# Local attention in units of two query blocks by all sixteen heads, in quarters of the matmul array

### What does this kernel compute?

```python
H, WIN = 16, 64                      # 16 heads of 8 features
qkv = (x @ Wqkv.T + bqkv).reshape(B, S, 3, H, d).transpose(2, 0, 3, 1, 4)
...
scores = jnp.einsum('bhncd,bhnld->bhncl', qc, kb) / np.sqrt(d)
scores = jnp.where(band, scores, -jnp.inf)       # query i sees keys i-32 .. i+31
attn = jax.nn.softmax(scores, axis=-1)
o = jnp.einsum('bhncl,bhnld->bhncd', attn, vb).reshape(B, H, S, d)
o = o.transpose(0, 2, 1, 3).reshape(B, S, D)
return o @ Wout.T + bout
```

### Which lines change?

A unit is now 2 blocks by all 16 heads. Queries are not stored and loaded any more: ScalarE writes them four times, each time masked (scale 0 or 1 by partition) so that only one head of each group of four is left. Row quarter g of the array (32 rows, four heads of features) gives the scores of its four heads by 32 queries, fp32, each quarter into a PSUM bank of its own; one mask instruction takes all eight pieces. Turned probabilities are now the moving side: values of 32 features are the stationary side, and each group of heads writes to a column quarter (32 output partitions). A second set of matmuls with a matrix of ones writes the sums to the same partitions, repeated. The output so comes transposed, with all four head positions; the projection uses four copies of the output weights, each with the other heads' rows zero, and adds them up. Folding and keeping are gone.

```diff
-    BB = 4
-    UB = 2 * BB
-    GU = HG * NB // UB
+    UB = 2
+    GU = NB // UB
     NU = NSEQ * GU
...
+                for h in range(2) if name == "q" else range(2, HG):
+                    x = eng.activation(qm[s % 2][:, :, h, :], X, ACT.Identity, bias=b_own[:, h:h + 1], scale=own[:, h:h + 1])
...
+        def scores(eng, u):
...
+            if u >= 1:
+                eng.wait_ge(sm_done.sem, sm_done.at(u - 1))
+            for i in range(UB):
+                b = v * UB + i
+                for g, rows in enumerate(quarter):
+                    at = g * SEQ + i * HALF
+                    x = eng.matmul(quad[:, at:at + KW], qm[s % 2][rows, b, :, :].rearrange("p h q -> p (h q)"), kT[s % 2][rows, b * QB:b * QB + KW], start=True, stop=True)
...
+            eng.scalar_tensor_tensor(sc[u % 4][:], quad[:].rearrange("p (r k) -> p r k", k=HALF)[:, :, 0:KW], scale,
+                                     band[:, None, :].to_broadcast([P, UR, KW]), ALU.mult, ALU.add).then_inc(sm_done.sem)
...
+        O, Z = (BO[:, k * HALF:(k + 1) * HALF].rearrange("p (h t) -> p h t", h=HG) for k in range(2))
...
+            for g, rows in enumerate(quarter):
+                eng.matmul(O[rows, :, at], vb[s % 2][:, v * UB + i, rows], pT[u % 2][:, i, g * P:(g + 1) * P], start=True, stop=True)
+            for g, rows in enumerate(quarter):
+                x = eng.matmul(Z[rows, :, at], ones_k[:], pT[u % 2][:, i, g * P:(g + 1) * P], start=True, stop=True)
+            x.then_inc(pv_done.sem)
...
+        def normalize(eng, u):
+            s, v = divmod(u, GU)
+            eng.wait_ge(pv_done.sem, pv_done.at(2 * u + 1))
+            eng.reciprocal(rc[:], Z).then_inc(on_done.sem)
...
+            eng.tensor_tensor(oT[s % 2][:, :, v * UT:(v + 1) * UT], O, rc[:], ALU.mult).then_inc(on_done.sem)
...
-            eng.reciprocal(R[:], O[:, :, GD]).then_inc(on_done.sem)
...
-            eng.tensor_tensor(Z[:], O[:, :, 0:GD], R[:, :, None].to_broadcast([P, UB, GD]), ALU.mult).then_inc(on_done.sem)
...
+                for h in range(HG):
+                    x = eng.matmul(X[:, t], oT[s % 2][:, h, t], w_own[:, h, :], start=h == 0, stop=h == HG - 1)
```

More of the change, by code:

```diff
@@ L28 @@
 KW = 96
+APART = 1280
 class Count:
@@ L1064, in front, with attention @@
             block.tensor(pe)
-def attention(nc, S, C, bank, K, a, host):
+def attention(nc, S, C, quad, bank, K, a, host):
     NB = SEQ // QB
     PADDED = SEQ + 2 * PAD
-    BB = 4
-    UB = 2 * BB
-    GU = HG * NB // UB
+    UB = 2
+    GU = NB // UB
     NU = NSEQ * GU
-    GD = HG * HD
-    RQ = 3
-    NG = NSEQ * HG
+    UR = HG * UB
+    HALF = SEQ // UB
+    UT = UB * QB
     scale = float(1.0 / np.sqrt(np.float32(HD)))
+    quarter = [slice(QB * r, QB * r + QB) for r in range(HG)]
     with ExitStack() as ctx:
@@ L1107, in attention @@
         pa = S.count("a_prep_act", NSEQ, ("out", "xT", "q", "k"))
[L1108 to L1111, removed]
+        v_added = S.count("a_values_added", NSEQ)
+        v_out = S.dma("a_v_stored", NSEQ)
         v_in = [S.dma(f"a_values{p}_in", NSEQ // 2, ("low", "mid", "high")) for p in range(2)]
-        bz_zero = S.count("a_bz_zeroed")
-        sc_done, sm_done, max_done, sub_done = S.count("a_scores_done", NU * 2), S.count("a_masked", NU * 2), S.count("a_max_done", NU), S.count("a_less_max", NU)
+        sc_done, sm_done, max_done, sub_done = S.count("a_scores_done", NU), S.count("a_masked", NU), S.count("a_max_done", NU), S.count("a_less_max", NU)
         exp_done, turned, pT_done = S.count("a_exp_done", NU), S.count("a_p_turned", NU * 2), S.count("a_p_copied", NU * 2)
-        pv_done, on_done, own_done = S.count("a_pv_done", NU * 2), S.count("a_out_dve", NU, ("rc", "on")), S.count("a_own_kept", NU)
-        ot_done = S.count("a_fold_done", NU)
-        oc_done, op_done, r_done, ob_done = S.count("a_oT_copied", NSEQ), S.count("a_proj_done", NSEQ), S.count("a_row_done", NSEQ), S.count("a_bias_added", NSEQ)
+        pv_done, on_done = S.count("a_pv_done", NU * 2), S.count("a_out_dve", NU, ("rc", "on"))
+        op_done, r_done, ob_done = S.count("a_proj_done", NSEQ), S.count("a_row_done", NSEQ), S.count("a_bias_added", NSEQ)
         norms = K["norms"][1]
@@ L1144, in set_ones @@
             eng.memset(ones[:], 1.0).then_inc(one_set.sem)
+            eng.wait_ge(one_set.sem, one_set.at(0, "row"))
+            eng.memset(ones_k[:], 1.0).then_inc(one_set.sem)
         def set_masks(eng):
             eng.memset(band[:], 0.0).then_inc(tri.sem)
-            eng.memset(own[:], 0.0).then_inc(tri.sem)
-            eng.memset(fold[:], 0.0).then_inc(tri.sem)
-            quarter = [slice(32 * r, 32 * r + 32) for r in range(HG)]
+            eng.memset(head[:], 1.0).then_inc(tri.sem)
+            eng.wait_ge(tri.sem, tri.at(0, "head"))
+            eng.affine_select(out=head[:], in_=head[:], compare_op=ALU.is_ge, fill=0.0, base=0, pattern=[[-HD, HEADS]], channel_multiplier=1).then_inc(tri.sem)
+            eng.wait_ge(tri.sem, tri.at(0, "low"))
+            eng.affine_select(out=head[:], in_=head[:], compare_op=ALU.is_ge, fill=0.0, base=HD - 1, pattern=[[HD, HEADS]], channel_multiplier=-1).then_inc(tri.sem)
             for r, p in enumerate(quarter):
-                eng.wait_ge(tri.sem, tri.at(0, f"ge{r - 1}" if r else "fold"))
+                eng.wait_ge(tri.sem, tri.at(0, f"ge{r - 1}" if r else "high"))
                 eng.affine_select(out=band[p, :], in_=band[p, :], compare_op=ALU.is_ge, fill=-1e30, base=0, pattern=[[1, KW]], channel_multiplier=-1).then_inc(tri.sem)
@@ L1163, in set_masks @@
-            eng.wait_ge(tri.sem, tri.at(0, "fold3"))
+            eng.wait_ge(tri.sem, tri.at(0, "le3"))
         def biases_pe(eng):
             eng.wait_ge(small.sem, small.at(0))
-            eng.transpose(BX[0][:, 0:2], b_rows[:], C["ident"][0:2, 0:2]).then_inc(bias_p.sem)
-            eng.wait_ge(one_set.sem, one_set.at(0))
+            eng.transpose(BX[:, 0:2], b_rows[:], C["ident"][0:2, 0:2]).then_inc(bias_p.sem)
+            eng.wait_ge(one_set.sem, one_set.at(0, "row"))
             eng.wait_ge(mats.sem, mats.at(5))
-            eng.matmul(BX[1][:, 0:2 * D], ones[:], b_vo[:], start=True, stop=True).then_inc(bias_p.sem)
+            eng.matmul(BO[:, 0:2 * D], ones[:], b_vo[:], start=True, stop=True).then_inc(bias_p.sem)
@@ L1190, in norm_out, with bank_of @@
             scaled(eng, T, xn, x_at(s)).then_inc(pa.sem)
-        BANK = dict(T=BX[0], q=BX[1], k=BX[0], v=BX[0], op=BX[1])
+        def bank_of(s, name):
+            return BO if s == 0 and name == "q" else BX
         def prep_pe(eng, s, name):
-            X = BANK[name]
+            X = bank_of(s, name)
             if name == "T":
@@ L1235, in prep_dve @@
[L1235 to L1256, removed]
@@ L1270, in set_keys @@
-        def set_keys(eng, n):
-            if n < RQ:
-                eng.wait_ge(zeroed.sem, zeroed.at(0, f"qd{n}"))
-            else:
-                eng.wait_ge(sc_done.sem, sc_done.at(2 * (2 * (n - RQ) + 1) + 1))
-            eng.wait_ge(strip_in[n % 2].sem, strip_in[n % 2].at(n // 2, "q"))
-            eng.tensor_copy(kT[n % RQ][:, PAD:PAD + SEQ], k_strips[n % 2][:]).then_inc(k_set.sem)
+                eng.copy(xT[:], BX[:]).then_inc(pa.sem)
+            elif name in ("q", "q2"):
+                if name == "q":
+                    if s == 0:
+                        eng.wait_ge(bias_d.sem, bias_d.at(0, "b_own"))
+                    if s >= 2:
+                        eng.wait_ge(sc_done.sem, sc_done.at(GU * (s - 1) - 1))
+                    eng.wait_ge(pp.sem, pp.at(s, "q"))
+                X = bank_of(s, "q")[:].rearrange("p (b q) -> p b q", q=QB)
+                for h in range(2) if name == "q" else range(2, HG):
+                    x = eng.activation(qm[s % 2][:, :, h, :], X, ACT.Identity, bias=b_own[:, h:h + 1], scale=own[:, h:h + 1])
+                if name == "q2":
+                    x.then_inc(pa.sem)
+            else:
+                eng.wait_ge(pp.sem, pp.at(s, "k"))
+                eng.activation(kT[s % 2][:, PAD:PAD + SEQ], BX[:], ACT.Identity, bias=b_cols[:, 1:2]).then_inc(pa.sem)
@@ L1278, in bias_out, with prep_dve @@
+        def prep_dve(eng, s):
+            eng.wait_ge(pp.sem, pp.at(s, "v"))
+            eng.tensor_tensor(v_tok[:], BX[:].rearrange("p (k d) -> p k d", d=D), b_all[:, 0:1, :].to_broadcast([P, NT, D]), ALU.add).then_inc(v_added.sem)
         def bias_out(eng, s):
@@ L1298, in root_next, with early @@
             norm_root(eng, 1)
+        QK = HG * SEQ + PADDED
         with ExitStack() as ahead:
-            q_strips, k_strips = ([ahead.enter_context(nc.sbuf_tensor(f"{name}{p}_a", [P, SEQ], F32)) for p in range(2)] for name in ("q_strips", "k_strips"))
-            tiles = [[ahead.enter_context(nc.sbuf_tensor(f"{name}{r}_a", [P, *shape], F32R)) for name, shape in (("qd", (NB, HG, QB)), ("kT", (PADDED,)))]
-                     for r in range(RQ)]
-        qd, kT = [t[0] for t in tiles], [t[1] for t in tiles]
```

(227 more changed lines are left out.)

125 lines of the change are left out of this document (40 added, 85 removed).

### What does the profiler show before the change?

How to read it: one execution, slowest core, us unless ns; L and a number is a source line. 1 busy time by engine, 2 the same in 40 slices (tenths; PEclk the granted TensorE clock), 3 DMA queues, 4 the chain that set the end, 5 groups by cost and what they waited for, 6 DMA issues and landing times. The chain is left out here.

```text
span 1885.3 us, 35727 instructions
## 1 busy us (share of the span) xinstructions
PE 1721.7 (91%) x12089; PEld 1499.5 (80%) x12089; DVE 1276.9 (68%) x2981; ACT 1105.5 (59%) x1953; POOL 1210.3 (64%) x1201
## 2 busy tenths in 40 slices
PE   7998898989999989986789999999899999999999
PEld 6887776777877868765667887788799999988887
DVE  2358988787897877979886437444467776656443
ACT  3476766666666766665654554343577776653442
POOL 4238797786877768788895716465555655544664
PEclk9999999999999989999889989999899999999999
DMA  5023333333333223332231401111454435201113
GB/s 149 1 82 110 108 100 103 97 98 95 99 94 110 93 77 110 104 92 79 91 90 37 138 11 47 37 47 60 142 173 140 123 113 155 70 20 39 47 50 105
DMA packets 121486, 166.74 MB, mean 88 GB/s; under 512 B 14710, under 2 KB 56732, under 8 KB 121308
## 3 DMA queue, kind: packets, MB, share of 16 engines
q1 hardware_dynamic: 114268, 148.86, 26.2%
q0 software_dynamic: 7040, 15.60, 2.6%
HBM read 114.20 MB, written 50.20 MB: 87 GB/s over the span
## 5 line engine op out<-in xcount | busy, mean ns | idle before, releaser
L827 POOL TENSOR_TENSOR db<-du_m,bt 128x512 f32<-128x512 f32 x256 | 328.2, 1283 | 125.6 <-DVE bank L832 124.8
L832 DVE TENSOR_TENSOR_SCAN bank<-bank,db 128x512 f32<-128x512 f32 x256 | 312.7, 1221 | 16.4 <-ACT bank L817 15.9
L858 POOL TENSOR_TENSOR y_m<-y_m,ph 128x512 f32<-128x512 f32 x240 | 312.6, 1303 | 2.0 <-DVE ph L847 2.0
L817 ACT ACTIVATE bank<-dt_m,a_neg 128x512 f32<-128x512 f32 x256 | 176.3, 689 | 83.7 <-DVE ph L847 77.0
L847 DVE TENSOR_TENSOR ph<-bank,ct 128x512 f32<-128x512 f32 x240 | 166.0, 692 | 8.2
L1349 POOL TENSOR_TENSOR s_a<-s_a,mx_a 128x768 f32<-128x768 f32 x64 | 94.1, 1470 | 87.0 <-DVE mx_a L1432 87.0
L1463 PE MATMUL bank<-vb_a,pT_a 96*128 96x64 f32 x1024 | 121.6, 272 | 0.0
L1463 PEld LDWEIGHTS bank<-vb_a,pT_a 96*128 96x128 f32 x1024 | 119.8, 192 | 0.0
L375 PEld LDWEIGHTS bank<-dn,hf1b 128*128 128x128 f32 x680 | 90.9, 195 | 16.3 <-DVE x_all L437 6.8
L375 PEld LDWEIGHTS bank<-dn,hf2b 128*128 128x128 f32 x680 | 91.1, 196 | 14.5 <-DVE x_all L437 6.7
L375 PEld LDWEIGHTS bank<-dn,hf0b 128*128 128x128 f32 x688 | 92.4, 196 | 11.2 <-issue 2.3
(11 more groups left out here) (480 smaller groups left out, 4861.4 us busy)
## 6 DMA issues: line engine op xcount, KB each, us to landing
bt<-bc_rows SPq DMA_DIRECT2D x128, 256.0 KB, 3.5
ct<-bc_rows SPq DMA_DIRECT2D x128, 256.0 KB, 3.4
sorted<-zero_row SPq DMA_DIRECT2D x64, 288.0 KB, 4.0
k_strips_a<-k_rows SPq DMA_DIRECT2D x32, 256.0 KB, 3.2
q_strips_a<-q_rows SPq DMA_DIRECT2D x32, 256.0 KB, 4.2
q_rows<-q_hi_a SPq DMA_DIRECT2D x16, 256.0 KB, 3.0
q_rows<-q_lo_a SPq DMA_DIRECT2D x16, 256.0 KB, 3.2
k_rows<-k_hi_a SPq DMA_DIRECT2D x16, 256.0 KB, 3.1
```

What stands on the lines that cost most here:

```text
L817: eng.activation(DH[J % 2][:], dt[s % 2][:, j % NH, :], ACT.Exp, scale=a_neg[:, j % NH, j // NH:j // NH + 1]).then_inc(da_done.sem)
L827: eng.tensor_tensor(db[J % RD][:], du[s % 2][:, j % NH, :], bt[N % RB][:], ALU.mult).then_inc(db_done.sem)
L832: eng.tensor_tensor_scan(DH[J % 2][:], DH[J % 2][:], db[J % RD][:], 0.0, ALU.mult, ALU.add).then_inc(hs_done.sem)
L858: eng.tensor_tensor(y[s % 2][:, j % NH, :], y[s % 2][:, j % NH, :], ph[J % RP][:], ALU.add).then_inc(ys_done.sem)
```

### How long did it take before?

| | us |
|---|---|
| median of three runs | 1879.2 |
| profiled execution | 1887.03 |
| its span | 1885.3 |
| busy PE / DVE / ACT / POOL over the span | 1721.7 / 1276.9 / 1105.5 / 1210.3 |
| stretch 1400 to 1450 (attention): busy PE / DVE / ACT / POOL | 49.20 / 34.58 / 35.02 / 27.06, granted clock 1.00 |
| stretch 1500 to 1550 (attention): busy PE / DVE / ACT / POOL | 49.60 / 35.74 / 37.95 / 29.55, granted clock 1.00 |
| VectorE's work once per sequence: 8 + 8 statistics and aggregates of two norms 2.5, values added 0.68, projection added 0.68, rest 0.3 | 4.1 |

### What did the forecast say?

The prediction took VectorE, with its long reciprocal, as the attention's new bound: 64 x 5.25 = 336 us, 35 more than 301, and 38 more with the projection's delay. Predicted 1,917 us, range 1,888 to 1,940; slower 0.80.

### Faster or slower?

Slower: a run takes 0.66% more time than it did.

The changed kernel takes 1890.8 us, the median of 10 runs (1887.61 to 1897.87), against 1879.42 us for the kernel before (10 runs, 1874.1 to 1889.47). The ratio is 1.0066, 95% interval 1.0045 to 1.0086: slower by 0.66%, some 12 us. The forecast was slower by 38 us.

What follows compares the result with a forecast made beforehand.

Steps and rivals of the forecast that it cites:

- VectorE's sum: Attention, VectorE per unit: mask 1.09, maximum 0.95, reciprocal 2.07, product 0.43, gaps 0.2, per-sequence work 0.5; together 5.25 us.
- TensorE set the pace before and would be relieved below 4 us a unit: Attention, TensorE: 4.28 us a unit before; without fold matmuls, with quarters and over four times the projection, under 4 us.
- A number of a reciprocal costs 7.5 ns, so 256 cost 2,070 ns: VectorE's reciprocal: 178 ns at 4 numbers and 208 at 8, extended to 256 numbers per partition, 2,070 ns.
- The mask costs two times 547 ns: VectorE's mask in each attention unit: 2 x 547 ns, 1.09 us.
- Between dependent instructions about 0.2 us a unit are lost: VectorE in each attention unit: about 0.2 us between dependent instructions, added to 4.54 us of instructions.
- The projection holds the weighing up by some us in total, 3 us in the sum: Attention: the longer projection delays the weighting by some us in total, taking 35 us more to 38.
- 336 us against the 301 of before: Attention: 64 units of 5.25 us on VectorE, 336 us, set against 301 before: 35 us more.
- The lower clock: Attention, rival from the fillers run: TensorE's 0.86 clock costs time; raising it towards 1.00 saves 8 to 12 us; no chance given.

### Why the forecast had the right side and three times the size

**What the change did.** It took the bound of the attention from TensorE and gave it to VectorE, at nearly the same pace: 304.2 us from first to last maximum against 301.1. TensorE's work in that stretch fell from 297.7 to 251.0 us, and this brought nothing, because VectorE's rose from 207.5 to 263.4 us and stands in the way together with 35.6 us in which it waits for TensorE.

**The main cause is the reciprocal of the repeated sums.** Before, a unit of the attention had 8 sums in each partition and their reciprocal took 208 ns; the matrix of ones now repeats each sum over 32 partitions, the sums are 256 in each, and the reciprocal took 1,751 ns, 64 times: 112.1 us where there were 13.3. With the reciprocal over half of the sums (953 ns) and nothing else changed the kernel took 1835.7 us, with 8 of them (207 ns) 1821.1 us, against 1890.8 for the change and 1880.4 for the kernel before on that chip. So without it the change would be faster by 59 us, ratio 0.9663 (0.9623 to 0.9703).

**The second cause is the fourfold projection.** It is 32 matmul records in one iteration, 3.81 us at the full clock and 5.4 us in six of eight places as it ran, ahead of the weighing that VectorE waits for. With a quarter of it the kernel took 1874.3 us, 16.5 us less. That alone would also have put the change on the faster side (0.9965, interval 0.9947 to 0.9982).

**The steps of the forecast, one by one.**

The step that failed is VectorE's sum: 5.25 us a unit, 64 times, 336 us against 301, and 3 us of waits on top. The mechanism was right, VectorE's long reciprocal as the new bound; four terms of the sum were too large, one too small.

- *TensorE set the pace before and would be relieved below 4 us a unit.* Right. With the short reciprocal one unit of matmuls takes 2.66 us where it had taken 4.28. Sixteen score records on four row quarters take 0.63 us where eight over all rows took 0.93; weighing and sums, 32 records on four column quarters, take 1.01 us where weighing and folding had taken 2.45. The Trainium skill (TensorE: Matmul & The Clock Gate, "Part 3: Packing small matmuls — row/col tiling") says that matmuls on different 32-row or 32-column parts of the array run concurrently. The trace agrees with it: 0.63 us over 16 records is 39 ns each, against 0.93 over 8, 116 ns; no run takes the quarters away alone. In the kernel before a unit's scores start at 1425.71 and the next unit's at 1429.99; between them stand turning, weighing and folding:

```profile
1426.64 1.06 PE L1444 MATMUL bank<-ident,s_a 128*96 128x128 f32 x8
1427.54 1.90 PE L1463 MATMUL bank<-vb_a,pT_a 96*128 96x64 f32 x16
1429.37 0.69 PE L1485 MATMUL bank<-fold_a,o_a 128*32 128x32 f32 x16
```

- *A number of a reciprocal costs 7.5 ns, so 256 cost 2,070 ns.* The mechanism was right: the price is per number, and six times the 1.03 ns that a number of the mask costs (547 ns for 384 numbers, 942 ns for 768). The size was off: 30 ns between two instructions of 4 and 8 numbers, one in SBUF and one in PSUM, were stretched over 248 numbers. Measured: 207, 953 and 1,751 ns at 8, 128 and 256, 6.2 ns a number. 0.32 us too much, 64 times: 20 us. The Trainium skill (VectorE: DVE Perf Modes, "First, the fixed hardware budget") says that a reciprocal is an iterated divide with a repeat count of 8; it gives no time for a number. No run here shows the iteration; what they show is the factor of 6, and whoever had taken the repeat count for a factor would have got 8.
- *The mask costs two times 547 ns.* One instruction over all 768 numbers took 942 ns: the start of the second had been counted, and it is gone. 0.15 us, 64 times: 10 us.
- *Between dependent instructions about 0.2 us a unit are lost.* The four instructions sum to 4.07 us and follow one another in 3.97. The two that use the result of the one before them begin about 0.03 us after its record ends (1519.33 after 1518.35 + 0.95); the two that do not, begin about 0.08 us before it (1518.35 against 1518.01 + 0.42). Together 0.3 us, 64 times: 19 us. This term came from no row.
- *The projection holds the weighing up by some us in total, 3 us in the sum.* Too little. VectorE waited 35.6 us in the stretch, 4.81 us in a single projection iteration, and with a quarter of the projection the kernel took 16.5 us less.
- *336 us against the 301 of before.* The two are not the same thing. 336 is all of VectorE's work in the attention, 301.1 only the stretch from the first to the last maximum. The changed kernel's stretch leaves out four of the 64 reciprocals and products and one mask and maximum (10.6 us), and of the work once per sequence 7 us (25.4 of 8 x 4.1 us lie in it): 18 us.

The errors of reciprocal, mask and gaps take the 336 us to 287; 35.6 us of waits make 323, and less the 18 us outside that is 305, where 304.2 were measured. So four errors, 67 us together, made the forecast too slow, and the waits, 33 us too few, made it too fast.

**The right side is in part luck.** With its terms put right the sum gives a stretch 3 us longer than before, hardly more than nothing. By the profiles 5 us more lie outside the stretch, which the sum did not cover, and the last 3 to 4 of the 12 us no profile shows. The measured 1890.8 us stand at the low end of the forecast range, 1,888 to 1,940.

**Outside the stretch** the profiles differ by little: from the last maximum to the end of the attention's last addition 20.5 us instead of 16.2, mostly the last projection (3.84 us instead of 1.05). From the 1191.5 us of before (1187.8 after) to the first maximum it is 157.2 us instead of 159.0; the strips are not loaded any more and ScalarE masks instead, but no run shows what each of the two is worth. The last stage took 220.1 us instead of 217.5, which no run here explains. These lines are the marker, before and then after:

```profile
L2015 PE MATMUL bank<-ident,hf_f x156: 270/273/328, 1191.5 to 1306.4; 128*128 128x128 f32 x156
```

```profile
L1925 PE MATMUL bank<-ident,hf_f x156: 270/272/328, 1187.8 to 1302.1; 128*128 128x128 f32 x156
```

Counted from them the changed kernel's profile is 8.2 us longer (-1.8 to the first maximum, +3.1 in the stretch, +4.3 to the end of the attention, +2.6 in the last stage), which fits the 12 us of the timed runs better than the 4.5 us between the two spans.

**The lower clock was a rival and is the smaller part.** TensorE's granted clock fell from 0.98 to 0.86 on average, with TensorE waiting for VectorE between its matmuls. With throw-away matmuls in its idle time the clock was 0.94, the six slow projections took 3.81 us instead of 5.4, and the kernel took 1888.1 us, 3 to 6 us less. Beside the 70 us of the reciprocal that is little; beside the 12 us by which the change is slower it is not. What a clock of 1.00 would give stays open.

### What carries over to other kernels?

Before sums are repeated by a matrix of ones to spare a later step, price every instruction that will run over the repeated numbers; over the same 256 numbers the reciprocal took 1,751 ns and the product 424, and a repeated sum is divided again for each copy. When an engine is relieved by nearly 40% (4.28 to 2.66 us a unit), ask which one is next and how far off it is: here VectorE stood at 69% of the stretch, and 1.5 us more per unit were all the room there was. For the pace of a saturated engine take the instructions' durations and no gaps, and fewer, longer instructions save their starts. Set the sum of all units against a time that holds all units too.

### What did the hardware show?

- The reciprocal on VectorE goes linearly with the numbers per partition, from PSUM: 207, 953 and 1,751 ns at 8, 128 and 256, 6.2 ns a number, where a number of the mask took 1.03 ns.
- VectorE's next instruction begins about 0.08 us before the record of the last ends, and about 0.03 us after it where it uses its result (the steady unit: 4.07 us of instructions in 3.97).
- Matmul records of 32x128 weights on four row quarters follow one another after 39 ns, those with 96x32 weights on four column quarters after about 27 ns (eight in 0.22 us), fp32, with 96 and 128 columns moving. A record of 128x128 weights and 128 moving columns takes about 117 ns (the projection's 32 records, 3.74 us from their start at 1462.09 to the next matmul's).
- TensorE at an average granted clock of 0.86 instead of 0.94 cost the kernel 3 to 6 us by the run with fillers, since VectorE had the pace. In the attention both levels, 2.4 and 1.2 GHz, occur: eight transposes took 1.08 us where the granted clock was 1.00 (1524.10) and 1.94 us where it was 0.50 (1539.66), after TensorE had waited 1.55 us for VectorE; a projection took 3.81 us at 1.00 and 5.44 us where the clock was 0.69 on average (1527.1 to 1532.6), after a wait of 1.94 us.
